# A graph-attention and expert-FFN kernel: VectorE's instructions in another order, with gathers, passes and idle products re-planned

## The chip, the cores and the metric

One NeuronCore of one Trainium2 chip runs the whole kernel. The metric is the device time in microseconds (us) of one execution, inputs in HBM to output in HBM; lower is better.

## The reference, cut to what matters

There are 6250 nodes of 256 features and 106250 edges sorted by destination. A block of graph attention (4 heads of 64) and a block of 8 experts follow each other, each behind a layernorm and each with a residual:

```python
ft = (layernorm(x) @ W).reshape(n, H, OUT)
e = leaky_relu(e_src[src] + e_dst[dst], 0.2)      # sums of ft * w_att per head
emax = segment_max(e, dst, n)
ex = exp(e - emax[dst])
a = ex / segment_sum(ex, dst, n)[dst] * dist
x = x + segment_sum(ft[src] * a, dst, n)
...
w = softmax(mean(layernorm(x), 0) @ Wr + br)      # over a batch of one: each node's own gates
h = relu(bn(layernorm(x) @ W1 + b1)); h = relu(bn(h @ W2 + b2)); y = h @ Wo + bo
x = x + sum over the 8 experts of y * w
```

## The kernel before, in words

Nodes come in 50 tiles of 125, worked on in 25 pairs. A tile's edges lie in a window of 128 x 18; each pair therefore gathers 36 rows of edges (a row is one indirect DMA of 128 table entries, line 675, issued by GpSimd, "POOL"), and its edges fall into four chunks c = 0 to 3 of nine columns, two for each tile.

After a setup that writes a table with `h W` and `e_src` to HBM, the program runs stages (`over_stages`). A stage works on three pairs at once: the FFN of pair f, the graph part of pair g = f + 1, and the preparation of pair a = f + 2. Stage n below is the one whose FFN is of pair n. Each engine's stage is one `body` with steps s = 0 to 8, and what is done in which step is written in a table of plans (`PLANS`, `STEADY`, lines 101 to 120). Engines meet by semaphores only, so the order that `body` writes for an engine is the order in which that engine's queue runs.

TensorE ("PE") does in step s: layer 1 of expert s (line 830, `bankH<-xT`), then layer 2 of expert s - 1 (line 830, `bankH<-h`), then layer 3 of expert s - 2 (line 859, into `bankY`), wrapping into the stage behind. Around them stand the routing (line 807), the transposes of the edge maxima (`turn_runs`, lines 743 and 744; `turn_carry`, line 749), the edge terms (line 761), the sums over edges (`aggregate`, lines 783 and 784, or 776) and the transposes of the normalised nodes (`turn_x1`, line 799).

VectorE ("DVE") does for the graph part of pair g:

- a pass: `runs` (two copies, line 1358, and two scans, lines 1360 and 1361), PE's `turn_runs`, `carries` (lines 1368 to 1372), PE's `turn_carry`, `logits` (lines 1399 to 1411). The steady plan has one pass for both tiles of the pair; pairs 0 to 4 have two, one for each tile.
- `edge_sum` (line 1377), and after ScalarE's exponentials `weigh` (line 1416) and the products of a chunk, `messages` (line 1423, in place in `gath`).
- the chunk for PE's fast path: ScalarE ("ACT") rounds it to `msg_hi` (`keep_high`, line 994), VectorE takes the rest, `msg_lo` (`low_part`, line 1429), and `aggregate` multiplies both by the chunk's one-hot matrix (`make_onehot`, line 1384). There is one buffer of `msg_hi` and `msg_lo`. Chunks that a plan does not list in `low` are summed by slower direct products (line 776).
- `residual` of each tile (lines 1435 to 1449) and `norm1` (lines 1453 and 1455).

Beside these it does for pair f the gates (`gates`, lines 1462 to 1467; `gates_sum`, lines 1472 to 1481) and, for each expert, the gated sum `add_y` (line 1498) that empties `bankY`; PE's next layer 3 waits for it (`y_added`). For pair a it does `place`, `make_onehot_t` (line 1392) and the one-hot matrices.

POOL's gathers are paced so that they do not run ahead at will: a row waits for a semaphore of a PE step. The first pairs (n < `DENSE`) follow a written list (`early`, made from `full`), the later ones the table `BEHIND`, starting at step `FROM` of the stage three before.

In the first pair only, PE fills waits with products that nobody reads (`stay_busy`, line 791).

Of the kernel before, what the change touches and what calls it, by code (L numbers as in the profile page):

```python
# [36 lines left out]
FROM = 6  # L37
# [49 lines left out]
class Plan:  # L87
# [7 lines left out]
    def __init__(self, sums, place=1, bounds=3, new=1, rows=3, onehots=None, residuals=None, products=None, passes=(), low=()):  # L95
        self.sums, self.place, self.bounds, self.new, self.rows, self.onehots = sums, place, bounds, new, rows, onehots
        self.residuals, self.passes, self.low, self.turn = residuals, passes, low, 7
        self.products = products or {s - 1: chunks for s, chunks in sums.items()}
# [15 lines left out]
PLANS = {0: Plan({2: (0,), 3: (1,), 5: (2,), 6: (3,)}, place=2, new=5, rows=5, onehots={3: (0, 1), 7: (2, 3)},
                 residuals={3: (0,), 6: (1,)}, passes=((0, (0,)), (3, (1,)))),
         1: Plan({3: (0,), 4: (1,), 6: (2, 3)}, new=6, rows=6, onehots={4: (0,), 6: (1,), 7: (2, 3)},
                 residuals={6: (0, 1)}, passes=((1, (0,)), (4, (1,)))),
         2: Plan(FOUR, new=5, rows=5, onehots=NEXT, residuals={5: (0,), 6: (1,)},
                 products={1: (0,), 2: (1,), 4: (2,), 5: (3,)}, passes=((0, (0,)), (3, (1,))), low=(0, 1, 3)),
         3: Plan(FOUR, new=5, rows=5, onehots=NEXT, residuals={5: (0,), 6: (1,)},  # L120
                 products={1: (0,), 2: (1,), 4: (2,), 5: (3,)}, passes=((0, (0,)), (3, (1,))), low=(0, 1, 3)),
         4: Plan(FOUR, new=4, rows=4, onehots=NEXT, residuals={5: (0,), 6: (1,)},
                 products={1: (0,), 2: (1,), 3: (2,), 4: (3,)}, passes=((0, (0,)), (2, (1,))), low=ALL),
         5: Plan(FOUR, new=3, onehots=NEXT, residuals={5: (0,), 6: (1,)}, passes=((1, (0, 1)),), low=(1, 2, 3))}

# [48 lines left out]
def gnn_ffn_kernel(nc, x, src, dst, dist, W, att_src, att_dst, Wr, br, W1, b1, g1, be1, m1, v1, W2, b2, g2, be2,  # L174
# [10 lines left out]
    with ExitStack() as ctx:  # L185
# [352 lines left out]
        def _(pool):  # L538
# [81 lines left out]
            def stage(f, behind):  # L620
# [9 lines left out]
            DENSE = 9  # L630
            full = ((2, 1, 1, 0), (1, 2, 1, 0), (2, 1, 2, 0), (3, 1, 2, 1), (1, 1, 2, 1), (1, 1, 2, 1), (1, 1, 2, 1), (2, 1, 2, 0))
# [4 lines left out]
                *stage(1, ((2, 1, 2, 0), (1, 2, 1, 0), (2, 1, 2, 0), (3, 1, 2, 1), (1, 1, 2, 1), (1, 1, 3, 1), (1, 1, 2, 1), (2, 1, 2, 0))),  # L636
# [45 lines left out]
        def _(pe):  # L682
# [191 lines left out]
            def body(f, g, a):  # L874
# [3 lines left out]
                for s in range(EX + 1):  # L878
# [206 lines left out]
        def _(dve):  # L1085
# [309 lines left out]
            def logits(g, k):  # L1395
# [9 lines left out]
                dve.wait_ge(ed_ready, g.n + 1)  # L1405
                own.did(dve.tensor_tensor(z[:].rearrange("p k (s t) -> p k s t", s=SEG), logit[:, :, :, 0:TE],
# [119 lines left out]
            def body(f, g, a):  # L1526
                plan = plan_of(g)
                for s in range(EX + 1):
                    run = f is not None and s < EX
                    if g is not None and not g.begins(1) and s == 0:  # L1530
                        edge_sum(g)
                    for k, tiles in plan.ends(s):
                        carries(g, k)
                        logits(g, k)
# [29 lines left out]
                    if g is not None:  # L1564
                        for u in plan.residuals.get(s, ()):
                            if u == 1:
                                residual(g, u)
                        if s == max(plan.residuals):
                            norm1(g, 0)
                            norm1(g, 1)  # L1570
                    if a is not None and s == plan.rows:
                        row_bounds(a)
                    for k, tiles in plan.ends(s):
                        weigh(g, k, tiles)
                        for c in plan.products.get(s, ()):
# [27 lines left out]
```

## Time and profile before

| what | us |
|---|---|
| median of 3 runs | 1655.62 |
| lowest and highest of them | 1654.14, 1664.69 |
| the profiled execution | 1653.05 |
| its span (first to last instruction) | 1651.3 |

Of the span PE was busy 1505.1 us (91%), VectorE 1227.9 (74%), POOL 1017.8 (62%) and ScalarE 743.2 (45%). Setup and pair 0 take the first 165 us; then come 25 stages, of which those from 9 to 22 repeat one pattern. The rows shown further down are read like this: a timeline row has its start in us from the span's start, its duration, the engine, the source line, the operation, what it writes and reads, and how many such instructions follow each other; in brackets stands how long the engine had been idle before it, and whose result ended that. "issue" there means that the profile shows nobody who released it.

### The profile page before, as it was taken

The page shows a single profiled execution, that of the slowest core. Times are in us where ns is not written, and L with a number is a line of the kernel's source. Part 1 is how long each engine was busy: PE and PEld are TensorE (multiplying, and loading weights), DVE is VectorE, ACT ScalarE, POOL GpSimd, SP SyncE. Part 2 cuts the span into 40 slices and gives each one's busy share as a digit, 9 for nine tenths or more (in the row PEclk, how much of TensorE's full clock was granted, in tenths as well). Part 3 has the DMA queues.
Part 4 walks back from the last instruction along what each step waited for, and adds up shares of the span by engine and source line. Part 5 has one row for each costly group of instructions (what it writes and reads, how often), then busy time and mean ns, then how long its engine had stood idle before and what let it go on. Part 6 is the DMA issues. An engine that isn't in the chain of part 4 may idle for free.

```text
span 1651.3 us, 24122 instructions
## 1 busy us (share of the span) xinstructions
PE 1505.1 (91%) x8458; PEld 1305.4 (79%) x8458; DVE 1227.9 (74%) x2301; ACT 743.2 (45%) x1292; POOL 1017.8 (62%) x951
## 2 busy tenths in 40 slices
PE   6827999989999999999999999999999999999998
PEld 4726887778778888888887888878888888788887
DVE  7736587778677787887877878778787887877751
ACT  3500344344344554455544455445454544545453
POOL 3166666767677767667766766766766776676000
PEclk9958999999999999999999999999999999999999
DMA  8776344343443434344343343434334334333000
GB/s 225 191 201 190 110 126 127 93 129 92 131 116 101 130 110 111 106 124 109 103 124 101 105 125 108 122 100 115 108 104 121 105 105 123 107 106 99 24 1 13
DMA packets 106070, 187.50 MB, mean 114 GB/s; under 512 B 38357, under 2 KB 70490, under 8 KB 105919
## 3 DMA queue, kind: packets, MB, share of 16 engines
q0 software_dynamic: 44688, 123.13, 27.7%
q1 hardware_dynamic: 60701, 62.29, 12.9%
q8 instruction: 69, 1.13, 0.3%
q10 hardware_dynamic: 560, 0.52, 0.2%
q14 instruction: 52, 0.43, 0.1%
HBM read 172.72 MB, written 14.42 MB: 113 GB/s over the span
## 4 chain that ended last, share of the span: by engine, by line
PE 66%; DVE 14%; issue 10%; ACT 5%; another core or an unknown queue 2%; DMA 2%; POOL 0%; SPq 0%; ACTq 0%; DVEq 0%
PE bankH L830 31%; PE bankY L859 15%; PE bankE L783 4%; PE bankE L784 4%; PE bankB L761 3%; PE bankE L776 3%; DVE msg_lo L1429 2%; DVE gath L1423 2%; ACT msg_hi L994 2%; DMA table<-gath 2%; ACT h L1022 2%; DVE x L1498 2%; DVE onehot L1384 1%; ACT L1012 1%
## 5 line engine op out<-in xcount | busy, mean ns | idle before, releaser
L675 POOL DMA_INDIRECT gath<-table,src_win x900 | 997.4, 1108 | 466.7 <-issue 216.8
L1022 ACT ACTIVATE h<-bankH,bn_shift,bn_scale 128x250 f32<-128x250 f32 x800 | 400.6, 555 | 434.6 <-PE bankH L830 332.6
L859 PE MATMUL bankY<-wo,h 128*125 128x256 f32 x1600 | 379.9, 380 | 10.5 <-issue 9.4
L830 PE MATMUL bankH<-h,w 128*128 128x250 f32 x1600 | 384.1, 383 | 2.5 <-ACT h L1022 2.5
L830 PE MATMUL bankH<-xT,w 128*128 128x250 f32 x1600 | 372.7, 375 | 4.4 <-issue 3.0
L859 PEld LDWEIGHTS bankY<-wo,h 128*125 128x125 f32 x1600 | 295.1, 188 | 58.3 <-issue 17.0
L830 PEld LDWEIGHTS bankH<-h,w 128*128 128x128 f32 x1600 | 298.7, 192 | 38.2 <-issue 3.1
L830 PEld LDWEIGHTS bankH<-xT,w 128*128 128x128 f32 x1600 | 296.2, 191 | 37.4 <-issue 5.5
L1429 DVE TENSOR_TENSOR msg_lo<-gath,msg_hi 128x2340 fp32r<-128x2340 f32 x89 | 231.0, 2595 | 105.4 <-issue 56.3
L994 ACT ACTIVATE msg_hi<-gath 128x2340 fp32r<-128x2340 f32 x89 | 191.7, 2154 | 194.4 <-PE bankE L784 106.6
L1498 DVE SCALAR_TENSOR_TENSOR x<-bankY,gate,x 125x256 f32<-125x256 f32 x400 | 174.1, 477 | 129.1 <-PE bankY L859 102.0
L1423 DVE TENSOR_TENSOR gath<-gath,bankC 128x2304 f32<-128x2304 f32 x100 | 254.2, 2547 | 0.4
L783 PE MATMUL bankE<-msg_hi,onehot 128*125 128x260 f32 x801 | 208.7, 297 | 39.4 <-DVE msg_lo L1429 30.7
L783 PEld LDWEIGHTS bankE<-msg_hi,onehot 128*125 128x125 f32 x801 | 150.6, 188 | 62.1 <-issue 61.4
L784 PE MATMUL bankE<-msg_lo,onehot 128*125 128x260 f32 x801 | 199.3, 285 | 0.0
L784 PEld LDWEIGHTS bankE<-msg_lo,onehot 128*125 128x125 f32 x801 | 151.2, 189 | 0.7
L1384 DVE TENSOR_TENSOR onehot<-iota,bankC 128x1125 fp32r<-128x1125 f32 x100 | 130.8, 1313 | 1.2 <-PE bankE L776 1.2
L761 PE MATMUL bankB<-edst_parts,onehot_t 125*128 125x12 bf16 x900 | 59.4, 209 | 32.0 <-issue 29.9
L761 PEld LDWEIGHTS bankB<-edst_parts,onehot_t 125*128 125x128 bf16 x900 | 59.2, 165 | 33.1 <-issue 30.2
L1004 ACT ACTIVATE std<-mv,eps_ln 125x1 f32<-125x1 f32 x50 | 14.7, 295 | 134.8 <-DVE mv L1449 97.4
L1392 DVE TENSOR_SCALAR onehot_t<-onehot_t,node_low 125x2304 bf16<-125x2304 bf16 x50 | 41.2, 826 | 23.3 <-issue 20.0
L776 PE MATMUL bankE<-gath,onehot 128*125 128x260 f32 x198 | 46.9, 393 | 2.3 <-DVE gath L1423 1.2
(190 smaller groups left out, 999.5 us busy)
## 6 DMA issues: line engine op xcount, KB each, us to landing
onehot_t<-dst_low SPq DMA_DIRECT2D x48, 576.0 KB
gath<-table,src_win POOLq DMA_INDIRECT x900
x_res<-in_x SPq DMA_DIRECT2D x25, 250.0 KB
out<-x SPq DMA_DIRECT2D x25, 250.0 KB
table<-gath SPq DMA_DIRECT2D x25, 227.5 KB
w<-in_L_ffn_W SPq DMA_DIRECT2D x8, 512.0 KB
gath<-in_x SPq DMA_DIRECT2D x5, 672.0 KB
wo<-in_L_ffn_Wo SPq DMA_DIRECT2D x4, 512.0 KB
```

The costliest lines, as they stand in the source:

```text
L675: pool.indirect_dma_start(gath[:, g.slot(u), t, :], None, table, bass.IndirectOffsetOnAxis(src_win[:, g.win, u, t:t + 1], 0)).then_inc(row ...
L761: mm = pe.matmul(bankB[:, 0:PARTS * SEG * TE].rearrange("p (k s t) -> p k s t", k=PARTS, t=TE)[:, :, u * H:(u + 1) * H, t], onehot_t[0:NT, ...
L783: pe.matmul(bankE[u][0:NT, 0:ROW], onehot[:, c, t, :], msg_hi[:, t, :], start=(cols + t == 0), stop=False)
L784: mm = pe.matmul(bankE[u][0:NT, 0:ROW], onehot[:, c, t, :], msg_lo[:, t, :], start=False, stop=(cols + t == TE - 1))
L830: mm = pe.matmul(target[:, hc * 2 * NT:(hc + 1) * 2 * NT], weights[:, e * KC + c, hc * P:(hc + 1) * P], operand(c), start=(c == 0), stop=( ...
L859: mm = pe.matmul(bankY[0:NT, u * D:(u + 1) * D], h2[:, e % 2, c, u, :], wo[:, e * KC + c, :], start=(c == 0), stop=(c == KC - 1))
L994: act.activation(msg_hi[:], gath[:, g.slot(c // 2), cols:cols + TC, :], ACT.Copy).then_inc(hi_ready, 1)
L1022: ins = act.activation(target[:, e % 2, hc, :, :].rearrange("p u n -> p (u n)"), source[:, hc * 2 * NT:(hc + 1) * 2 * NT], ACT.Relu, bias= ...
L1384: dve.tensor_tensor(onehot[:, c, :, :], iota[:].unsqueeze(1).broadcast_to([P, TC, NT]), rel[:, a.par, u, cols:cols + TC].unsqueeze(2).broa ...
L1423: dve.tensor_tensor(rows, rows, wgt[:, u * TE + cols:u * TE + cols + TC, :].unsqueeze(3).broadcast_to([P, TC, H, DH]), ALU.mult).then_inc( ...
L1429: dve.tensor_tensor(msg_lo[:], whole, msg_hi[:].bitcast(F32), ALU.subtract).then_inc(lo_ready, 1)
L1498: ins = dve.scalar_tensor_tensor(acc[:, u, :], bankY[0:NT, u * D:(u + 1) * D], gate[0:NT, f.par, u, e:e + 1], acc[:, u, :], ALU.mult, ALU.add)
```

## The change

Nothing that is computed changes. VectorE's `body` is written in another order: in step 0 `runs` stands ahead of `edge_sum`; `logits` stands behind `low_part` and not directly behind `carries`; `add_y` stands ahead of `residual` and of the one-hots; both residuals of the steady plan are in step 6 (they were in 5 and 6), and the one-hots of chunks 2 and 3 both in step 7 (they were in 6 and 7). The plans give pairs 4 and 5 one plan and pairs 6 to 9 two passes, at steps 0 and 1, in place of one, and put pair 0's second half one step later. POOL's list runs to pair 10 (`DENSE` 11 for 9) with 38 rows a stage for 40, and `FROM` is 7. `stay_busy` gets 14 products for 8 after chunk 3, and 4 more behind `turn_x1`. Lines from 640 on are some 6 to 9 higher in the kernel after.

```diff
-FROM = 6
+FROM = 7
...
-NEXT = {4: (0,), 5: (1,), 6: (2,), 7: (3,)}
+NEXT = {4: (0,), 5: (1,), 7: (2, 3)}
...
-STEADY = Plan(FOUR, new=2, onehots=NEXT, residuals={5: (0,), 6: (1,)}, passes=((0, (0, 1)),), low=ALL)
...
+STEADY = Plan(FOUR, new=2, onehots=NEXT, residuals={6: (0, 1)}, passes=((0, (0, 1)),), low=ALL)
...
+for n in (6, 7, 8, 9):
+    PLANS[n] = Plan(FOUR, new=3, onehots=NEXT, residuals={6: (0, 1)}, passes=((0, (0,)), (1, (1,))), low=ALL)
...
-            DENSE = 9
...
+            DENSE = 11
...
                 mm.then_inc(xT_done, 1)
+                stay_busy(g, 4)
...
                             if c % 2:
-                                stay_busy(g, 8)
+                                stay_busy(g, 8 if c < 2 else 14)
...
-                    if g is not None and not g.begins(1) and s == 0:
-                        edge_sum(g)
+                    if s == 0:
+                        for k, tiles in plan.begins(s):
+                            runs(g, k, tiles)
+                        if g is not None and not g.begins(1):
+                            edge_sum(g)
                     for k, tiles in plan.ends(s):
                         carries(g, k)
-                        logits(g, k)
...
                         if c in plan.low:
                             low_part(g, c)
+                    for k, tiles in plan.ends(s):
+                        logits(g, k)
...
+                    if run and (s >= 2 or not f.begins(1)):
+                        add_y(*before(f, s, 2))
+                    if 0 in plan.residuals.get(s, ()):
+                        residual(g, 0)
                     if a is not None:
                         for c in plan.onehots.get(s, ()):
                             make_onehot(a, c)
-                    for k, tiles in plan.begins(s):
-                        runs(g, k, tiles)
-                    if run and (s >= 2 or not f.begins(1)):
-                        add_y(*before(f, s, 2))
```

Three places of VectorE's queue show the move. The first is steps 5 and 6 of a steady stage, before; `x1<-bankY` is an expert sum, `rden` to `mv` a residual:

```order
L1429 TENSOR_TENSOR msg_lo<-gath,msg_hi 128x2340 [waits hi_ready]
L1423 TENSOR_TENSOR gath<-gath,bankC 128x9x256
L1435 TENSOR_SCALAR rden<-bankE0 125x4 [waits x_in1,agg_done]
L1437 RECIPROCAL rden<-rden 125x4 [waits dve_step]
L1441 TENSOR_TENSOR x1<-bankE0,rden 125x256 [waits out_stored1,dve_step]
L1445 TENSOR_TENSOR x1<-x1,x_res 125x256 [waits dve_step]
L1447 BN_STATS stats<-x1 125x6 [waits dve_step]
L1449 BN_AGGR mv<-stats 125x2 [waits dve_step]
L1384 TENSOR_TENSOR onehot<-iota,bankC 128x1125 [waits agg_done]
L1498 SCALAR_TENSOR_TENSOR x1<-bankY,gate,x1 125x256 [waits y_added,y_done]
L1498 SCALAR_TENSOR_TENSOR x1<-bankY,gate,x1 125x256
L1429 TENSOR_TENSOR msg_lo<-gath,msg_hi 128x2340 [waits hi_ready]
```

The same place after:

```order
L1438 TENSOR_TENSOR msg_lo<-gath,msg_hi 128x2340 [waits hi_ready]
L1432 TENSOR_TENSOR gath<-gath,bankC 128x9x256
L1507 SCALAR_TENSOR_TENSOR x1<-bankY,gate,x1 125x256 [waits y_added,y_done]
L1507 SCALAR_TENSOR_TENSOR x1<-bankY,gate,x1 125x256
L1391 TENSOR_TENSOR onehot<-iota,bankC 128x1125 [waits agg_done]
L1438 TENSOR_TENSOR msg_lo<-gath,msg_hi 128x2340 [waits hi_ready]
L1507 SCALAR_TENSOR_TENSOR x1<-bankY,gate,x1 125x256 [waits y_added,y_done]
L1507 SCALAR_TENSOR_TENSOR x1<-bankY,gate,x1 125x256
L1444 TENSOR_SCALAR rden<-bankE0 125x4 [waits x_in0,agg_done]
```

The first residual has left its place between the products of chunk 3 and the expert sum, and stands behind the next low part and the next expert sum.

The second place is VectorE from step 7 of a steady stage into step 0 of the one behind, before; `ed` is the edge sum, `logit_r` to `rsub` the gates:

```order
L1384 TENSOR_TENSOR onehot<-iota,bankC 128x1125 [waits agg_done]
L1498 SCALAR_TENSOR_TENSOR x1<-bankY,gate,x1 125x256 [waits y_added,y_done]
L1498 SCALAR_TENSOR_TENSOR x1<-bankY,gate,x1 125x256
L1377 TENSOR_REDUCE ed<-bankB 128x144 [waits edge_done]
L1462 TENSOR_TENSOR logit_r<-bankA,br_all 125x16 [waits route_done]
L1465 TENSOR_REDUCE rmax<-logit_r 125x2 [waits dve_step]
```

The same place after:

```order
L1507 SCALAR_TENSOR_TENSOR x1<-bankY,gate,x1 125x256 [waits y_added,y_done]
L1507 SCALAR_TENSOR_TENSOR x1<-bankY,gate,x1 125x256
L1391 TENSOR_TENSOR onehot<-iota,bankC 128x1125 [waits agg_done] x2
L1365 COPY logit<-gath 128x4x18 [waits rows_in2]
L1365 COPY logit<-gath 128x4x18 [waits rows_in3]
L1367 SCALAR_TENSOR_TENSOR prefix<-reset,logit 128x152 [waits dve_step]
L1368 SCALAR_TENSOR_TENSOR suffix<-reset,logit 128x152
L1384 TENSOR_REDUCE ed<-bankB 128x144 [waits edge_done]
L1471 TENSOR_TENSOR logit_r<-bankA,br_all 125x16 [waits route_done]
```

The expert sum now stands ahead of two one-hots, and the maxima (`logit` to `suffix`) ahead of the edge sum and the gates, which they followed.

The third place is VectorE at step 3 of stage 3 (graph part of pair 4), where the second pass ends and the first chunk is due, before:

```order
L1368 TENSOR_TENSOR row_max<-bankC,row_new 8x254 [waits runs_turned]
L1371 SCALAR_TENSOR_TENSOR row_max<-row_reset,row_max 8x128 [waits dve_step]
L1372 SCALAR_TENSOR_TENSOR row_max<-row_reset,row_max 8x128
L1399 TENSOR_TENSOR prefix<-prefix,bankC 128x8x2 [waits carry_back]
L1401 SCALAR_TENSOR_TENSOR suffix<-reset,prefix 128x152 [waits dve_step]
L1403 SCALAR_TENSOR_TENSOR logit<-reset,suffix 128x152 [waits dve_step]
L1406 TENSOR_TENSOR z<-logit,ed 128x288 [waits ed_ready,dve_step]
L1409 SCALAR_TENSOR_TENSOR z<-z 128x288 [waits dve_step]
L1411 TENSOR_TENSOR z<-z 128x144 [waits dve_step]
L1429 TENSOR_TENSOR msg_lo<-gath,msg_hi 128x2340 [waits hi_ready]
```

The same place after:

```order
L1375 TENSOR_TENSOR row_max<-bankC,row_new 8x254 [waits runs_turned]
L1378 SCALAR_TENSOR_TENSOR row_max<-row_reset,row_max 8x128 [waits dve_step]
L1379 SCALAR_TENSOR_TENSOR row_max<-row_reset,row_max 8x128
L1438 TENSOR_TENSOR msg_lo<-gath,msg_hi 128x2340 [waits hi_ready]
L1406 TENSOR_TENSOR prefix<-prefix,bankC 128x8x2 [waits carry_back]
```

The low part stands between `carries` and `logits`, and no longer behind both.

## Rows read from the trace of the kernel before

**Rows 1.** Stretches: length, busy us (instructions) by engine, PEclk, DMA share, GB/s

```profile
224.35:352.09 127.74, 117.88 (x654) 101.83 (x653) 97.84 (x184) 53.70 (x90) 88.36 (x83) 0.99 0.43 117
352.09:478.81 126.72, 116.80 (x650) 100.92 (x649) 95.43 (x173) 55.54 (x91) 90.05 (x81) 0.97 0.40 112
478.81:717.55 238.74, 226.41 (x1290) 197.54 (x1289) 188.13 (x325) 116.09 (x184) 167.77 (x150) 0.99 0.41 112
717.55:1544.60 827.05, 783.33 (x4510) 682.91 (x4508) 656.64 (x1134) 407.13 (x644) 561.85 (x496) 1.00 0.40 109
```

**Rows 2.** Waits of PE in stages 9 to 22 (717.55 to 1544.60): total, times, longest

```profile
PE bankE L783 <- DVE msg_lo L1429: 21.5, 17, 2.8
PE bankC L743 <- DVE suffix L1361: 7.9, 13, 0.7
PE bankY L859 <- issue: 7.3, 13, 0.6
PE bankE L783 <- issue: 5.4, 10, 0.5
```

**Rows 3.** Timeline of PE, steps 5 and 6 of stage 10

```profile
816.94 0.36 PE L783 MATMUL bankE<-msg_hi,onehot 128*125 128x260 f32 x1 [1.33 <-DVE msg_lo L1429]
...
823.29 1.96 PE L859 MATMUL bankY<-wo,h 128*125 128x256 f32 x8 [0.56 <-issue]
825.79 0.36 PE L783 MATMUL bankE<-msg_hi,onehot 128*125 128x260 f32 x1 [0.54 <-issue]
```

**Rows 4.** Timeline of VectorE, steps 5 and 6 of stage 10

```profile
819.18 0.15 DVE L1435 TENSOR_SCALAR rden<-bankE 125x4 f32<-125x4 f32 x1
...
821.06 1.30 DVE L1384 TENSOR_TENSOR onehot<-iota,bankC 128x1125 fp32r<-128x1125 f32 x1
...
823.06 2.59 DVE L1429 TENSOR_TENSOR msg_lo<-gath,msg_hi 128x2340 fp32r<-128x2340 f32 x1
```

**Rows 5.** Timeline of PE, steps 0 and 1 of stage 10

```profile
778.94 1.89 PE L859 MATMUL bankY<-wo,h 128*125 128x256 f32 x8
781.43 0.28 PE L743 MATMUL bankC<-ident,prefix 128*8 128x128 f32 x1 [0.60 <-DVE suffix L1361]
...
781.66 1.86 PE L830 MATMUL bankH<-xT,w 128*128 128x250 f32 x8
783.44 0.28 PE L749 MATMUL bankC<-ident,row_max 8*128 8x8 f32 x2
```

**Rows 6.** Timeline of VectorE, steps 0 and 1 of stage 10

```profile
774.89 0.87 DVE L1498 SCALAR_TENSOR_TENSOR x<-bankY,gate,x 125x256 f32<-125x256 f32 x2 [1.32 <-issue]
775.68 0.59 DVE L1377 TENSOR_REDUCE ed<-bankB 128x144 f32<-128x432 f32 x1
777.35 0.17 DVE L1462 TENSOR_TENSOR logit_r<-bankA,br_all 125x16 f32<-125x16 f32 x1 [1.07 <-issue]
...
777.86 0.81 DVE L1392 TENSOR_SCALAR onehot_t<-onehot_t,node_low 125x2304 bf16<-125x2304 bf16 x1
779.21 0.17 DVE L1472 TENSOR_REDUCE rsum<-rexp 125x2 f32<-125x16 f32 x1 [0.54 <-ACT rexp L1012]
...
780.15 0.35 DVE L1358 COPY logit<-gath 128x72 f32<-128x72 f32 x2
...
781.29 0.85 DVE L1498 SCALAR_TENSOR_TENSOR x<-bankY,gate,x 125x256 f32<-125x256 f32 x2
782.06 0.40 DVE L1368 TENSOR_TENSOR row_max<-bankC,row_new 8x254 f32<-8x254 f32 x1
```

**Rows 7.** Timeline of PE in stage 2, behind a wait

```profile
309.92 3.60 PE L830 MATMUL bankH<-h,w 128*128 128x250 f32 x8
```

**Rows 8.** Timeline of PE ahead of stage 0

```profile
162.25 0.65 PE L799 MATMUL bankA<-ident,xn 125*128 125x125 f32 x4 [1.42 <-DVE xn L1455]
```

**Rows 9.** Timeline of ScalarE, step 5 of stage 10

```profile
812.02 2.15 ACT L994 ACTIVATE msg_hi<-gath 128x2340 fp32r<-128x2340 f32 x1 [2.80 <-PE bankE L784]
```

**Rows 10.** Timeline of POOL, step 7 of stage 10

```profile
829.28 1.07 POOL L675 DMA_INDIRECT gath<-table,src_win  x1 [0.30 <-issue]
```

More of the change, by code:

```diff
@@ L87, with __init__ @@
 class Plan:
-    def __init__(self, sums, place=1, bounds=3, new=1, rows=3, onehots=None, residuals=None, products=None, passes=(), low=()):
+    def __init__(self, sums, place=1, bounds=3, new=1, rows=3, onehots=None, residuals=None, products=None, passes=(), low=(), turn=7):
         self.sums, self.place, self.bounds, self.new, self.rows, self.onehots = sums, place, bounds, new, rows, onehots
-        self.residuals, self.passes, self.low, self.turn = residuals, passes, low, 7
+        self.residuals, self.passes, self.low, self.turn = residuals, passes, low, turn
         self.products = products or {s - 1: chunks for s, chunks in sums.items()}
@@ L106, in ends, with weighs @@
         return self.begins(s - 1)
+    def weighs(self, s):
+        if not self.ends(s) or self.begins(s):
+            return []
+        return (self.ends(s - 1) if self.begins(s - 1) else []) + self.ends(s)
 ALL = tuple(range(CHUNKS))
 FOUR = {3: (0,), 4: (1,), 5: (2,), 6: (3,)}
-NEXT = {4: (0,), 5: (1,), 6: (2,), 7: (3,)}
-NONE = Plan({})
-STEADY = Plan(FOUR, new=2, onehots=NEXT, residuals={5: (0,), 6: (1,)}, passes=((0, (0, 1)),), low=ALL)
[L114 to L124, printed above, removed]
@@ new lines @@
+NEXT = {4: (0,), 5: (1,), 7: (2, 3)}
+SPLIT = {1: (0,), 2: (1,), 4: (2,), 5: (3,)}
+NONE = Plan({}, onehots={}, residuals={})
+STEADY = Plan(FOUR, new=2, onehots=NEXT, residuals={6: (0, 1)}, passes=((0, (0, 1)),), low=ALL)
+PLANS = {0: Plan({2: (0,), 3: (1,), 6: (2,), 7: (3,)}, place=2, new=6, rows=6, onehots={3: (0, 1), 8: (2, 3)},
+                 residuals={3: (0,), 7: (1,)}, passes=((0, (0,)), (4, (1,))), turn=8),
+         1: Plan({3: (0,), 4: (1,), 6: (2, 3)}, new=6, rows=6, onehots={6: (0, 1), 7: (2, 3)},
+                 residuals={6: (0, 1)}, passes=((1, (0,)), (4, (1,))))}
@@ L127, in plan_of @@
+for n in (2, 3):
+    PLANS[n] = Plan(FOUR, new=5, rows=5, onehots=NEXT, residuals={6: (0, 1)}, products=SPLIT, passes=((0, (0,)), (3, (1,))), low=(0, 1, 3))
+for n in (4, 5):
+    PLANS[n] = Plan(FOUR, new=4, rows=4, onehots=NEXT, residuals={6: (0, 1)}, products={1: (0, 1), 4: (2,), 5: (3,)}, passes=((0, (0,)), (2, (1,))), low=ALL)
+for n in (6, 7, 8, 9):
+    PLANS[n] = Plan(FOUR, new=3, onehots=NEXT, residuals={6: (0, 1)}, passes=((0, (0,)), (1, (1,))), low=ALL)
 def plan_of(g):
@@ L1543, in body @@
                             low_part(g, c)
+                    for k, tiles in plan.ends(s):
+                        logits(g, k)
+                    if a is not None and s == plan.place:
+                        place(a)
+                    if s > 0:
+                        for k, tiles in plan.begins(s):
+                            runs(g, k, tiles)
                     if run and s == 2:
@@ L1559, in body @@
                             make_onehot(a, c)
[L1560 to L1570 removed]
+                    if 1 in plan.residuals.get(s, ()):
+                        residual(g, 1)
+                        norm1(g, 0)
+                        norm1(g, 1)
                     if a is not None and s == plan.rows:
                         row_bounds(a)
[L1573 removed]
+                    for k, tiles in plan.weighs(s):
                         weigh(g, k, tiles)
+                    if plan.ends(s):
                         for c in plan.products.get(s, ()):
```

12 lines of the change are left out of this document (4 added, 8 removed).

## The prediction

> **What bounds the kernel now.** I read the stretches first: they give each group of stages its length and PE's share of it. In stages 9 to 22, which are alike, PE is busy 783.33 of 827.05 us, so 43.7 us are idle, 3.1 in each of 14 stages; stages 1 and 2 have 9.86 idle of 127.74, stages 3 and 4 have 9.92 of 126.72, stages 5 to 8 have 12.33 of 238.74 [rows 1]. VectorE is busy 407 to 657 of the 827, POOL 562: neither is full. The reader is to see that PE is the bound and that only its idle time can be won; if all of it went in stages 1 to 22, that would be 75.8 us.
>
> Second, the waits of PE, which say for whom it stands idle. In stages 9 to 22 the first chunk sum after a low part takes 21.5 us in 17 waits, the maxima's transpose 7.9 in 13, the third layer (for the expert sum that frees its bank) 7.3 in 13, and chunk sums with no releaser shown 5.4 in 10 [rows 2]. Nearly all are waits for VectorE, so its order, more than its load, sets the end.
>
> Third, one steady stage, instruction by instruction. In step 6 PE waits 0.56 for the expert sum and 0.54 for the low part of chunk 3 [rows 3], because VectorE first does a residual (819.18 to 821.06, 1.88 us) and a one-hot, then the sum, then the low part at 823.06 [rows 4]. In step 0 PE waits 0.60 for the maxima [rows 5], which VectorE starts at 780.15, behind edge sum, gates and a one-hot transpose [rows 6].
>
> **The change part by part.** The sums are made against the profiled execution, 1653.05 us; the median of the runs is 2.57 above it, and I add that at the end.
>
> *Steps 5 to 7, steady stages.* The residual leaves its place. The expert sum then starts some 1.9 us earlier, before PE asks for it at 822.7, and the low part of chunk 3 is ready when PE asks, so the waits of 0.56 and 0.54 go. A wait costs PE some 0.16 more than its figure: without one, an instruction starts 0.17 before the modelled end of the last (781.66 + 1.86 = 783.52, the next starts at 783.44 [rows 5]; elsewhere a little more). That is -1.42. What is late next: the two residuals now run one behind the other, 2 x 1.88, behind the last chunk sum, and two norms behind these, while PE reaches the transposes of step 7 1.42 us earlier. Walked through, they miss each other by 0.3; bounds 0 and 1.4. I take 0.3: net -1.1.
>
> *Step 7 into step 0.* Here the order costs something. The last expert sums end VectorE's wait at 774.89 and the next row begins at 775.68; a row's time to its successor is some 0.1 below its duration. Before, the wait ahead of them (1.32) lay behind a one-hot; now both one-hots stand behind the sums. From 775.68: two one-hots of 1.2, 778.1; maxima 1.14, 779.3; edge sum 0.5, 779.8; gates 0.5, 780.3; one-hot transpose 0.7, 781.0; gates' second half 0.94, 781.9; expert sum 0.77, 782.7; carries, three of 0.40 with the third's latency, 783.9 [rows 4, 6]. PE, freed of its wait, does the transposes at 778.94 + 1.89 - 0.17 = 780.66 (781.43 before) and asks for the carries 2.01 later (783.44 - 781.43), at 782.67 [rows 5]. So the maxima's wait goes (-0.77 in start), and a new wait of 1.3 stands at line 749. Behind the waiting transpose PE's whole queue stands, layer 2 first, and ScalarE with it. Net +0.5, bounds 0 (the one-hots overlap the bank's wait after all) and +1.8 (a gate row, an exponential or the sum comes late as well). Together a steady stage gains 0.6; 14 of them 8.4.
>
> *Step 5.* The largest wait stays, I take it. ScalarE starts chunk 2's high part only after 2.80 us, released by the sum of chunk 1 [rows 9], and so the low part comes late and PE waits 1.33 [rows 3]. The change doesn't touch what is ahead of it.
>
> *Stages 1 and 2.* The second passes' `logits` stand in front of the low part, and residuals in front of expert sums. With the new order I expect the listed waits to go and the new wait at the head to come in both: -9.86 + 2 x 1.3 = -7.3. One more thing goes with the wait: in stage 2 eight layer-2 products take 3.60 us [rows 7], where eight take 1.86 [rows 5], -1.7. Together -9.0. Bounds: -11.6 (no new wait) and 0.
>
> *Stages 3 and 4.* PEclk is 0.97 there [rows 1], and 9.92 idle. Pair 4's second pass keeps its place behind two products, so its wait largely stays, and the new head wait comes twice; what the low part ahead of `logits` gives is left: -2. Bounds -7 and +3.
>
> *Stages 5 to 8.* A second pass in each costs VectorE copies, scans and carries again (1.14 + 1.2 [rows 6]) and the logits, about as long (an estimate from the same rows). VectorE has room (188 busy of 239 [rows 1]), the place is the crowded head. The gain of step 6 against this: 0, bounds -3 and +6.
>
> *Start and gathers.* The idle products fill a wait of 1.42 [rows 8]; four more may overrun the next by 0.4: +0.4. Gathers come a step later. The row that PE's fourth chunk sum paces starts at 829.28 and ends at 830.35 [rows 10]; the maxima that need it would start 59.1 (827.05 / 14) after 778.1, at 837.2. That leaves 6.8 us for its landing, which these rows don't show: cost nothing, and the third rival if it does.
>
> Sum: -8.4 - 9.0 - 2 + 0 + 0.4 = -19.0, 1634.0 for the profiled execution, 1636.6 for the median.
>
> *A rule that speaks against it.* The rows: in stage 2, behind a wait, layer 2 ran at half the pace [rows 7], and yet over stages 9 to 22, with a wait of some 1.3 in nearly each, the granted clock was 1.00 [rows 1, 2], the upper of the two levels (2.4 GHz). The Trainium skill, page "TensorE: Matmul & The Clock Gate", Part 1, section "What's actually happening", says that the throttled state is the default and that activity releases it; an idle engine falls to 1.2 GHz. By that rule a new wait in each stage could bring the clock down each time; by the rows waits of this length mostly don't. It is the fourth rival.
>
> **The rivals.**
>
> First, the head gives back what step 6 gains (chance 0.22). For it: VectorE's chain from 775.68 to 783.9 has no slack, and each row that is late shifts the carries. Against: nothing in it waits by my walk. At +1.1 for the head the steady stages give 0, and stages 1 and 2 some -6: 1650.
>
> Second, the late signal goes too (0.15). The 2.80 of rows 9 has no cause that I can name; another rhythm of the queues may end it. Against: nothing ahead of it moves much. 14 x (1.33 + 0.16) = 20.9 less: 1616.
>
> Third, slower: rows come late (0.13). The place is the maxima, which now lead step 0 and hold edge sum, gates and carries behind them, so PE at line 749 too, one for one. For it: rows are released a step later, and pairs up to 10 on 38 rows a stage for 40. Against: the 6.8 us. The change starts to lose when rows are 0.95 us late over 20 stages (3 to 22), 19.0 / 20, and is 1% slower from 1.8 us; at 2.2 us late it is 1681.
>
> Fourth, PE's clock falls behind the new wait (0.05): 14 x (3.60 - 1.86) = 24.4 more, 1661.
>
> That the order isn't what it says is excluded: it stands in the queue.
>
> **How the numbers follow.** The forecast, 1637 (0.45), runs from 1628 to 1647 by the bounds of the parts. One per cent is about what a measurement of this kernel tells from no change: faster means below 1639.1, slower above 1672.2. Of the forecast's 0.45, 0.33 lies below 1639.1; the second rival adds 0.15: faster 0.48. The rest of the forecast 0.12, the first rival 0.22, the fourth 0.04 and 0.02 of the third: same 0.40. What is left of the third and fourth: slower 0.12. The range for 8 in 10 reaches to the second rival below and to the fourth above: 1614 to 1661.
>
> **What would show it.** Right: line 859's wait in step 6 gone in stages 9 to 22, line 743's gone, a new wait of 1.3 at line 749 (its line after) in each, the wait of 1.3 in step 5 still there, stages of 58.5 us; stages 1 and 2 together 119 us. Wrong: VectorE waiting for gathered rows at the maxima (third rival), a wait at 749 over 1.9 (first), msg_lo's wait below 0.5 (second), PEclk below 0.98 in stages 9 to 22 (fourth).

## The result, and the profile after

The kernel after takes 1716.32 us (median of 10 runs, 1707.71 to 1727.8) where the kernel before, timed beside it, takes 1664.89: the ratio is 1.0323 (95% interval 1.0286 to 1.0359). It is slower; the forecast was 1637, 1.1% faster. The runs of this study fell on different chips, on which the kernel before took between 1631 and 1665 us, so a ratio is always against the kernel before on the same chip. The ratios are those of the fast runs of both kernels, and differ by up to 0.4% from the quotients of the medians beside them.

The same four stretches as in [rows 1], of the kernel after (stages 1 and 2, 3 and 4, 5 to 8, 9 to 22; a stage is counted from its routing products):

```profile
226.84:352.43 125.59, 119.05 (x653) 103.44 (x652) 97.44 (x184) 54.11 (x90) 87.33 (x79) 0.97 0.41 114
352.43:488.68 136.25, 123.16 (x653) 104.48 (x652) 100.98 (x184) 57.62 (x92) 86.15 (x77) 0.92 0.37 100
488.68:748.53 259.85, 234.48 (x1305) 200.00 (x1304) 204.18 (x366) 115.03 (x184) 178.55 (x151) 0.97 0.38 106
748.53:1606.02 857.49, 792.49 (x4509) 689.51 (x4508) 662.36 (x1138) 404.62 (x644) 575.79 (x502) 0.99 0.39 106
```

The span grew by 61.1 us (1712.4 against 1651.3): 9.5 in stages 3 and 4, 21.1 in 5 to 8, 30.4 in 9 to 22; what comes ahead of stage 3 and behind stage 22 cancels to 0.1 us. In the last of these 21.3 is PE's idle time (65.0 against 43.7) and 9.2 its busy time at a lower clock, for the same products. PE's waits in stages 9 to 22, to be set beside [rows 2]:

```profile
PE bankE L789 <- DVE msg_lo L1438: 25.3, 14, 2.8
PE bankC L755 <- DVE row_max L1379: 21.6, 14, 2.6
PE bankH L837 <- issue: 6.9, 8, 2.0
PE bankH L837 <- ACT xT L1015: 5.2, 6, 2.0
PE bankC L749 <- DVE suffix L1368: 3.9, 4, 1.4
```

The third layer's wait for the expert sum (7.3 before) is gone, as forecast, and the wait for the carries (L755) has come, 1.5 in each stage for a forecast 1.3. The low part's wait in step 5 (L789) stays, 25.3 for 21.5. New and not forecast is the third and fourth row: all but 0.8 us of it is layer 1 of the next stage, which waits for the transposed nodes `xT`. One boundary, from stage 8 into 9, shows why. PE first, then ScalarE, VectorE and POOL:

```profile
743.13 0.59 PE L805 MATMUL bankA<-ident,xn 125*128 125x125 f32 x4
743.56 1.89 PE L866 MATMUL bankY<-wo,h 128*125 128x256 f32 x8
746.77 1.93 PE L837 MATMUL bankH<-xT,w 128*128 128x250 f32 x8 [1.31 <-issue]
...
754.32 0.28 PE L749 MATMUL bankC<-ident,prefix 128*8 128x128 f32 x1 [1.33 <-DVE suffix L1368]
...
758.84 0.29 PE L755 MATMUL bankC<-ident,row_max 8*128 8x8 f32 x2 [2.44 <-DVE row_max L1379]
```

```profile
746.03 0.59 ACT L1015 ACTIVATE xT<-bankA 128x500 f32<-128x500 f32 x1 [2.94 <-remote]
```

```profile
749.66 0.88 DVE L1507 SCALAR_TENSOR_TENSOR x<-bankY,gate,x 125x256 f32<-125x256 f32 x2 [6.70 <-remote]
750.46 2.55 DVE L1391 TENSOR_TENSOR onehot<-iota,bankC 128x1125 fp32r<-128x1125 f32 x2
```

```profile
734.43 3.38 POOL L681 DMA_INDIRECT gath<-table,src_win  x1 [0.30 <-issue]
738.11 0.95 POOL L681 DMA_INDIRECT gath<-table,src_win  x1 [0.30 <-issue]
...
746.91 0.95 POOL L681 DMA_INDIRECT gath<-table,src_win  x1 [0.30 <-issue]
749.90 0.95 POOL L681 DMA_INDIRECT gath<-table,src_win  x1 [2.05 <-remote]
```

PE's transposes end at 743.72, and ScalarE, which waits for nothing else, starts on them at 746.03: 2.3 us late. Layer 3 ends at 745.45, and VectorE, idle for 6.70 us, starts the sum at 749.66: 4.2 us late. The word "remote" says that the profile matched the releaser's event to no instruction; PE's events stand at 746.01 and 749.64, 0.02 us ahead of these two starts. Meanwhile POOL issues eight gathers 1.25 us apart, from 738.11 to 747.9, and the two one-hots stand behind the sum that waits.

### The profile page after: what moved, and what is told of

Its sections match the earlier page's. It is cut to its first block, busy times and chain, and to the rows that moved or that the text cites. A ratio compares the mean times of both kernels' runs of the same rounds, so it can differ in the third digit from the quotient of the medians.

```text
span 1712.4 us, 24300 instructions
## 1 busy us (share of the span) xinstructions
PE 1531.8 (89%) x8498; PEld 1320.6 (77%) x8498; DVE 1255.2 (73%) x2357; ACT 742.1 (43%) x1293; POOL 1039.2 (61%) x951
## 4 chain that ended last, share of the span: by engine, by line
PE 53%; DVE 24%; issue 8%; another core or an unknown queue 7%; ACT 4%; DMA 3%; SPq 1%; POOL 0%; ACTq 0%; DVEq 0%
PE bankH L837 25%; PE bankY L866 13%; DVE onehot L1391 4%; DVE x L1507 4%; PE bankE L789 4%; PE bankE L790 3%; DVE msg_lo L1438 3%; DVE gath L1432 2%; PE bankE L782 2%; PE bankB L767 2%; DMA table<-gath 2%; ACT h L1029 2%; ACT msg_hi L1001 1%; DVE onehot_t L1399 1%
## 5 line engine op out<-in xcount | busy, mean ns | idle before, releaser
L681 POOL DMA_INDIRECT gath<-table,src_win x900 | 1018.9, 1132 | 517.5 <-issue 227.4
L837 PE MATMUL bankH<-h,w 128*128 128x250 f32 x1600 | 396.8, 391 | 5.4 <-issue 2.1
L837 PE MATMUL bankH<-xT,w 128*128 128x250 f32 x1600 | 379.1, 380 | 21.4 <-issue 13.7
L837 PEld LDWEIGHTS bankH<-xT,w 128*128 128x128 f32 x1600 | 298.5, 193 | 60.5 <-issue 28.2
L837 PEld LDWEIGHTS bankH<-h,w 128*128 128x128 f32 x1600 | 302.6, 195 | 50.9 <-issue 15.5
L866 PEld LDWEIGHTS bankY<-wo,h 128*125 128x125 f32 x1600 | 300.1, 190 | 49.8 <-issue 6.4
L789 PE MATMUL bankE<-msg_hi,onehot 128*125 128x260 f32 x810 | 212.9, 299 | 32.2 <-DVE msg_lo L1438 32.2
L790 PE MATMUL bankE<-msg_lo,onehot 128*125 128x260 f32 x810 | 203.5, 287 | 0.0
L789 PEld LDWEIGHTS bankE<-msg_hi,onehot 128*125 128x125 f32 x810 | 153.4, 189 | 54.0 <-issue 53.1
L767 PE MATMUL bankB<-edst_parts,onehot_t 125*128 125x12 bf16 x900 | 59.3, 209 | 29.8 <-issue 27.7
L767 PEld LDWEIGHTS bankB<-edst_parts,onehot_t 125*128 125x128 bf16 x900 | 59.2, 165 | 30.9 <-issue 27.9
L755 PEld LDWEIGHTS bankC<-ident,row_max 8*128 8x128 f32 x70 | 7.4, 142 | 54.0 <-DVE row_max L1379 52.5
```

Of the source, the lines that this page charges most:

```text
L681: pool.indirect_dma_start(gath[:, g.slot(u), t, :], None, table, bass.IndirectOffsetOnAxis(src_win[:, g.win, u, t:t + 1], 0)).then_inc(row ...
L767: mm = pe.matmul(bankB[:, 0:PARTS * SEG * TE].rearrange("p (k s t) -> p k s t", k=PARTS, t=TE)[:, :, u * H:(u + 1) * H, t], onehot_t[0:NT, ...
L789: pe.matmul(bankE[u][0:NT, 0:ROW], onehot[:, c, t, :], msg_hi[:, t, :], start=(cols + t == 0), stop=False)
L790: mm = pe.matmul(bankE[u][0:NT, 0:ROW], onehot[:, c, t, :], msg_lo[:, t, :], start=False, stop=(cols + t == TE - 1))
L837: mm = pe.matmul(target[:, hc * 2 * NT:(hc + 1) * 2 * NT], weights[:, e * KC + c, hc * P:(hc + 1) * P], operand(c), start=(c == 0), stop=( ...
L866: mm = pe.matmul(bankY[0:NT, u * D:(u + 1) * D], h2[:, e % 2, c, u, :], wo[:, e * KC + c, :], start=(c == 0), stop=(c == KC - 1))
```

## The experiments

Theory 1: PE's semaphore signals come late while POOL issues gathers back to back, and the change brought such a run to the boundary between stages. Theory 2: VectorE's new order is by itself too long there. Theory 3: the second passes of pairs 6 to 9. Lengths in us, from the starts of the routing in each trace; kernels with one number under "chip" ran on one chip beside each other:

| kernel | chip | median, before beside it | ratio (95%) | stages 3-8 | 9-22 |
|---|---|---|---|---|---|
| before | 1 | 1664.89 | | 365.5 | 827.1 |
| after | 1 | 1716.32, 1664.89 | 1.0323 (1.0286-1.0359) | 396.1 | 857.5 |
| a_oldgather | 2 | 1700.83, 1632.19 | 1.0396 (1.0345-1.0446) | 385.2 | 862.4 |
| b_newgather | 2 | 1645.05, 1632.19 | 1.0071 (1.0043-1.0099) | 378.1 | 806.5 |
| half_after | 2 | 1606.43 (one run) | | 363.4 | 797.8 |
| half_before | 2 | 1602.77 (one run) | | 348.3 | 805.1 |
| f_tail | 3 | 1624.81, 1631.76 | 0.9960 (0.9934-0.9986) | 373.3 | 799.0 |
| g_head | 3 | 1714.94, 1631.76 | 1.0497 (1.0459-1.0535) | 392.7 | 868.0 |
| e_even | 3 | 1671.39, 1631.76 | 1.0279 (1.0207-1.0352) | 385.6 | 830.3 |
| before_again | 3 | 1631.76 | | 368.2 | 804.9 |
| m_pause | 4 | 1705.02, 1657.14 | 1.0253 (1.0179-1.0327) | 399.4 | 854.1 |
| h_onehots | 4 | 1675.53, 1657.14 | 1.0124 (1.0042-1.0207) | 380.8 | 836.3 |
| l_tail_onepass | 4 | 1663.33, 1657.14 | 1.0027 (0.9990-1.0063) | 383.4 | 820.7 |
| after_again | 4 | 1714.95 (one run) | | 389.9 | 858.1 |
| n_tail_oldg_onepass | 5 | 1615.12, 1630.64 | 0.9912 (0.9882-0.9941) | 362.2 | 799.2 |
| n_tail_oldg | 5 | 1626.51, 1630.64 | 0.9966 (0.9940-0.9992) | 374.4 | 799.0 |
| i_res5 | 5 | 1679.80, 1630.64 | 1.0289 (1.0252-1.0326) | 382.2 | 848.1 |
| before_again2 | 5 | 1630.64 | | 364.9 | 804.6 |
| j_onehots_back | 6 | 1658.02, 1654.63 | 1.0026 (0.9996-1.0055) | 379.2 | 828.4 |
| after_third | 6 | 1712.80, 1654.63 | 1.0321 (1.0232-1.0409) | 389.3 | 866.2 |

**a_oldgather and b_newgather: POOL's list exchanged.** Each has the other kernel's list:

```diff
-FROM = 7
+FROM = 6
...
-            DENSE = 11
+            DENSE = 9
```

> The kernel after with POOL's gather list, DENSE and FROM of before; everything else as after. Theory 1 (late signals: while POOL issues gathers back to back, PE's semaphore increments arrive late; the change lets gathers run later and in longer unbroken runs, into steps 7 to 1, where they now hold the transposes' and the expert sums' receivers): most of the loss goes, ratio to before 1.00 to 1.01, steady stages 58.5 to 59.5 us. Theory 2 (VectorE's order itself: both residuals and norms behind the last chunk sum, and the chain to the carries, are too long): ratio stays at 1.025 to 1.035, steady stages 60 to 62 us. Theory 3 (the second passes of pairs 6 to 9): ratio about 1.02, with stages 5 to 8 still 65 to 67 us and the later ones near 59.

> The kernel before with POOL's gather list, DENSE and FROM of after; everything else as before. Theory 1: slower than before by 1.5 to 3 per cent, PE's waits on late signals grow. Theory 2: same as before within 0.5 per cent. Theory 3: same as before.

The new order loses with the old list too, and the new list costs the old order 0.7%. Beside before_again, on another chip, that is 378.1 against 368.2 in stages 3 to 8, and only 806.5 against 804.9 in 9 to 22. The list is not the cause of the loss in stages 9 to 22; theory 1 in its first form, by which the list moves the run of gathers, falls.

**half_after and half_before: every second gather left out.** From pair 2 on; the waits for rows are set to the smaller number. Half of the rows then hold old data, so these two show times and not results.

```diff
+                        if t % 2 == 0 or g.n < 2:
                             pool.indirect_dma_start(gath[:, g.slot(u), t, :], None, table,
```

> The kernel after with the gathers of odd columns left out from pair 2 on (half of the rows hold old data), all waits of the pacing kept. Theory 1: PE's signals are on time nearly everywhere, the waits for the transposed nodes at the stage's start vanish, steady stages 56.5 to 58 us. Theory 2: steady stages stay at 60 us or more, since VectorE's order is unchanged.

> The kernel before with the gathers of odd columns left out from pair 2 on (half of the rows hold old data), all waits of the pacing kept. Theory 1: the 1.3 us wait in step 5 (the late signal of chunk 1's sum) goes, steady stages 57.3 to 57.8 us, slower than or equal to those of the kernel after with the same left out. Theory 2: the stage is shorter than that of the kernel after with the same left out by 1 us or more.

In stages 9 to 22 the new order is now 7.3 us shorter than the old one, where a_oldgather took 862.4 on the same chip with all gathers: the loss there needs them. That the two kernels end within 4 us of each other is a balance: in stages 3 to 8 the new order stays 15.1 longer. PE's waits in stages 9 to 22, of half_before and then of half_after, with all that is longer than 1 us in sum:

```profile
PE bankC L744 <- DVE suffix L1362: 9.2, 14, 0.7
PE bankY L860 <- DVE x L1499: 7.8, 14, 0.6
PE bankE L784 <- DVE msg_lo L1430: 7.6, 14, 0.5
```

```profile
PE bankC L756 <- DVE row_max L1380: 16.9, 14, 1.2
PE bankH L838 <- ACT h L1030: 1.9, 12, 0.2
```

The waits of 0.5 to 0.7 for maxima, sum and low part go, one of 1.2 for the carries comes, and the wait in step 5 is in neither, but b_newgather hardly has it on this chip either (its step 5 takes 7.6 us, 9.0 on chip 1). The stage takes 57.0 us (797.8 / 14) against 57.5. Without late signals the change does what was worked out for a steady stage, to 0.1 us (0.5 won for 0.6).

Every trace with all gathers gives the link between the two: for each semaphore event of PE, the number of gathers that POOL had issued in an unbroken row (less than 1.35 us from start to start) when the last product ahead of it that raises this semaphore ended, and by how much the event came after that end (18 traces, stages 0 to 22):

| gathers in the row | signals | over 0.3 us late | mean, us |
|---|---|---|---|
| 0 to 2 | 7895 | 11% | 0.16 |
| 3 or 4 | 3142 | 26% | 0.42 |
| 5 | 667 | 76% | 1.24 |
| 6 | 476 | 68% | 1.51 |
| 7 | 241 | 100% | 1.92 |
| 8 or more | 123 | 100% | 3.4 |

Signals of ScalarE and VectorE come within 0.04 us whatever POOL does. The lateness rises with the count, but the count doesn't settle it. In the kernel after the transposes' signals of stages 9 to 22 come 1.7 us late at 4.2 gathers in the row, both in the mean; in g_head, on another chip, 0.07 late at 5.0. A few products' records can be missing, too, which makes single signals look later than they are.

**f_tail and g_head: one half of the order undone.** f_tail puts steps 5 to 7 back, g_head the head:

```diff
 f_tail
-NEXT = {4: (0,), 5: (1,), 7: (2, 3)}
+NEXT = {4: (0,), 5: (1,), 6: (2,), 7: (3,)}
-residuals={6: (0, 1)}
+residuals={5: (0,), 6: (1,)}
 (and add_y behind the one-hots)
 g_head
-                    if s == 0:
-                        for k, tiles in plan.begins(s):
-                            runs(g, k, tiles)
 (and the same three lines behind gates_sum, ahead of add_y)
```

> The kernel after with VectorE's steps 5 to 7 as before (first residual in step 5, a one-hot in each of steps 6 and 7, the one-hots ahead of the expert sum); the head, passes, gathers, idle products as after. Theory 1 as the runs have left it (PE's signals come late wherever POOL's gathers run unbroken; the shorter steps 5 to 7 leave the unbroken run no time to end before the stage's end, and the route's and the transposes' late signals then hold VectorE in front of the carries): most of the loss in stages 9 to 22 goes, steady stages within 0.7 us of those of before on the same chip, ratio 1.01 to 1.02. Theory 2 (the head's order by itself is too long for the carries): steady stages stay 2 us or more above before, ratio 1.03 or more.

> The kernel after with the head as before (in step 0 the edge sum first, the maxima behind the gates and ahead of the expert sum); steps 5 to 7, passes, gathers, idle products as after. Theory 1: the wait for the late route signal still holds the maxima and with them the carries, steady stages stay 2 us or more above before, ratio 1.03 or more. Theory 2: steady stages within 0.7 us of before, ratio 1.01 to 1.02.

f_tail wins all of the loss back and a little more; stages 9 to 22 take 57.1 us against 57.5 of before_again. Of its waits in stages 9 to 22 the two for the expert sum and the low part stand as before, that for the maxima is gone, and one of 3.6 in all for the carries has come. g_head loses as much as the kernel after or more, though the kernel after wasn't timed on this chip; nearly all that PE waits in its stages 9 to 22 is

```profile
PE bankC L749 <- DVE suffix L1368: 59.7, 14, 4.5
```

So the maxima ahead of the gates are worth having, and the move in steps 5 to 7, from which the forecast took its steady gain, is what loses.

**e_even and m_pause: the same order, gathers paced otherwise.**

```diff
 steady rows in steps 0 to 7:
-4, 3, 4, 7, 5, 5, 5, 3
+5, 4, 4, 6, 5, 4, 4, 4   (e_even)
+5, 6, 5, 8, 5, 4, 2, 1   (m_pause)
```

> The kernel after with the steady pacing more even: 5, 4, 4, 6, 5, 4, 4, 4 rows in steps 0 to 7 for 4, 3, 4, 7, 5, 5, 5, 3, still 36 a stage. Theory 1: POOL's unbroken run ends before step 7, the signals of the transposes and the route come within 0.3 us, steady stages 57.5 to 59 us. Theory 2: no change, 60 to 62 us.

> The kernel after with the steady pacing changed to 5, 6, 5, 8, 5, 4, 2, 1 rows in steps 0 to 7 (still 36), so that POOL's run has an end before the stage's boundary; VectorE's order untouched. Theory 1 (an unbroken run of five or more gathers makes PE's signals late; the change put such a run on the boundary): the route's and the transposes' signals on time in stages 9 to 22, these stages 57 to 58.5 us, time 25 to 40 us below that of the kernel after. Theory 2 (the two one-hots at the head alone make the carries late, whatever POOL does): stages stay at 60 to 62 us.

e_even is between: of the 14 stages eight take 57.0 to 59.0, six 61.2 to 61.5. m_pause shows the mechanism and misses the gain. Its waits in stages 9 to 22:

```profile
PE bankC L755 <- DVE row_max L1379: 16.3, 13, 1.3
PE bankH L837 <- issue: 10.3, 24, 1.8
PE bankE L789 <- DVE msg_lo L1438: 6.5, 6, 3.1
PE bankB L767 <- issue: 6.3, 14, 1.2
PE bankH L837 <- ACT h L1029: 2.7, 8, 1.3
...
PE bankH L837 <- ACT xT L1015: 0.5, 1, 0.5
```

At the boundary the signals are nearly on time (the transposes' 0.25 us late in the mean, 1.7 in the kernel after): the carries' wait is the forecast 1.3, that for `xT` is gone. But the run of gathers, and with it late signals of 3 to 4 us, has moved to steps 2 and 3 (L767, L837), and step 3 takes 12.5 us in the mean for 9.8. The lateness goes where the run goes. Most of these late signals stand at 0 to 4 in the table's count, though POOL pauses little there: an issue of 1.06 us for 0.95 is enough to break a row as it is counted.

**h_onehots, i_res5, j_onehots_back: which part of the move.** h_onehots makes the one-hots of chunks 2 and 3 behind step 6's norms; j_onehots_back makes them in steps 6 and 7 ahead of the expert sum, as before; i_res5 leaves them and puts the first residual back:

```diff
 h_onehots
-NEXT = {4: (0,), 5: (1,), 7: (2, 3)}
+NEXT = {4: (0,), 5: (1,), 6: (2, 3)}
 j_onehots_back
-NEXT = {4: (0,), 5: (1,), 7: (2, 3)}
+NEXT = {4: (0,), 5: (1,), 6: (2,), 7: (3,)}
 i_res5
-residuals={6: (0, 1)}
+residuals={5: (0,), 6: (1,)}
```

> The kernel after with the one-hots of chunks 2 and 3 behind the norms of step 6, ahead of step 7's expert sum; both residuals still in step 6, the expert sum still ahead of the first residual. Theory 1: the head loses 2.5 us of VectorE work, but the signals at the boundary are still late unless the one-hots slow a gather there: stages 57 to 60 us, with the route's signal deciding stage by stage. Theory 2: stages 56 to 57 us in all of 9 to 22, below before.

> The kernel after with the first residual back in step 5 from pair 2 on; the expert sums ahead of the one-hots and both last one-hots in step 7 as after. If the one-hots in step 7 carry the loss at the boundary (they leave POOL unhindered from the low part of step 6 on and stand in front of the maxima), stages 9 to 22 stay at 60 to 62 us; if the residual does, they fall to 57 to 58.5 us.

> The kernel after with only the one-hots back: chunk 2's in step 6, chunk 3's in step 7, each ahead of the expert sum as before; both residuals stay in step 6, behind the expert sum; all else as after. If the two one-hots between the stage's last expert sum and the maxima carry the loss, the wait for the carries in step 1 falls below 0.5 us, the clock keeps its upper level in stages 9 to 22, and these stages are 56.5 to 58 us long on a chip where before takes 57.4, 58 to 59.5 where it takes 59.1. If the residual's move carries it too, the transposes' signal is still late and stages stay above 59.5.

h_onehots, beside after_again on one chip, takes stages 9 to 22 from 858.1 to 836.3 us: the wait for the carries falls from 21.4 to 0.3, those for `xT` (10.0) and in step 5 (28.1) stay. That is inside theory 1's 57 to 60 a stage.

Beside after_third on one chip, j_onehots_back takes stages 9 to 22 from 866.2 to 828.4 us and the kernel to 1.0026. Of PE's waits there the carries' has shrunk from 25.9 to

```profile
PE bankC L755 <- DVE row_max L1379: 7.5, 10, 1.8
```

and the wait for `xT` from 12.5 to 0.7. Another has come in its place,

```profile
PE bankH L837 <- issue: 14.5, 16, 1.0
```

of which 13.8 are in step 7: there layer 2 waits 1.0 a stage for ScalarE, which in one stage stands idle for 4.37 us, to 780.06, until the first residual's statistics let it go on, and a one-hot now stands ahead of that residual. So the residuals' move has a price of its own beside these one-hots. The wait in step 5 stays too (20.8).

i_res5 keeps most of the loss: 848.1 in stages 9 to 22, beside 804.6 of before_again2 on the same chip. One boundary of i_res5, PE and then VectorE:

```profile
844.34 1.89 PE L866 MATMUL bankY<-wo,h 128*125 128x256 f32 x8
...
856.91 0.28 PE L755 MATMUL bankC<-ident,row_max 8*128 8x8 f32 x2 [2.44 <-DVE row_max L1379]
857.13 3.51 PE L837 MATMUL bankH<-h,w 128*128 128x250 f32 x8
```

```profile
847.74 0.88 DVE L1507 SCALAR_TENSOR_TENSOR x<-bankY,gate,x 125x256 f32<-125x256 f32 x2 [4.03 <-PE bankY L866]
848.54 2.55 DVE L1391 TENSOR_TENSOR onehot<-iota,bankC 128x1125 fp32r<-128x1125 f32 x2
```

Here `xT` and the route are on time; only the sum's signal is 1.5 us late (846.23 to 847.74). It and the 2.5 us of one-hots behind it make the wait 2.44, and behind that wait eight layer-2 products take 3.51 us instead of 1.86 [rows 5]; the granted clock from 857.1 to 860.5 is

```profile
857.10:860.50 3.40, 3.40 (x11) 2.56 (x11) 2.81 (x9) 0.00 (x0) 0.00 (x0) 0.54 0.09 29
```

So the one-hots carry the loss at the boundary. Before, one of them filled VectorE's wait for the sum and stood in nobody's way: in before_again2, on the same chip, the same signal comes 1.5 to 1.6 us late in nine of 14 stages, and PE's one wait there, for the maxima, is still 0.6.

**l_tail_onepass, n_tail_oldg, n_tail_oldg_onepass: what is worth keeping.** All have f_tail's steps 5 to 7. "onepass" takes the second passes of pairs 6 to 9 away, "oldg" has POOL's list of before.

```diff
-for n in (6, 7, 8, 9):
-    PLANS[n] = Plan(FOUR, new=3, ...
```

> The kernel after with steps 5 to 7 as before and pairs 6 to 9 in one pass (the steady plan). Both theories: stages 9 to 22 at 57.1 us as without the second part. Stages 5 to 8 fall from 59 to 62 us to 57 to 59 if their rows arrive in time, 1605 to 1615 us, ratio 0.98 to 0.99; if the rows come late the maxima wait for them, and the time is as with two passes or worse.

> As n_tail_oldg_onepass, but pairs 6 to 9 in two passes as in the kernel after. If the second passes cost by themselves, stages 5 to 8 are 2 to 3 us each above those with one pass, 8 to 12 us in all; if they only cost through late rows, no difference beyond 3 us.

> The kernel after with steps 5 to 7 as before, POOL's list, DENSE and FROM of before, and pairs 6 to 9 in one pass: of the change only the head's order, the low parts ahead of the logits, the plans of pairs 0 to 5 and the idle products are left. If gathers and second passes carry the loss of stages 3 to 8, these stages fall to within 10 us of before in sum and the ratio is 0.985 to 0.997; if it is the order in the early stages, they stay 15 to 25 us above and the ratio is 1.00 to 1.01.

On one chip the second passes cost 12.2 us (374.4 against 362.2 in stages 3 to 8; 10.5 of it in stages 5 to 8, where they stand), and they give nothing back. With the new list, one pass was no better than before (chip 4): in stages 5 to 8 of l_tail_onepass VectorE waits 15.1 us for gathered rows at the maxima, in three waits, and its stages 9 to 22 take 58.6 for an expected 57.1, with 20.8 of the low part's wait in step 5. What is left in n_tail_oldg_onepass, the head's order, the low parts ahead of the logits, the plans of pairs 0 to 5 and the idle products, is 0.9% faster than the kernel before: ratio 0.9912 (0.9882 to 0.9941). Its waits in stages 9 to 22:

```profile
PE bankY L864 <- issue: 7.8, 14, 0.6
PE bankE L787 <- DVE msg_lo L1436: 7.0, 13, 0.5
PE bankC L753 <- DVE row_max L1377: 4.1, 12, 0.4
```

The two of step 6 that the change set out from stand as before; the carries' wait is 0.3 a stage.

## Why the prediction was wrong

*Steps 5 to 7, -1.1 a stage.* Right in what it said: L859's wait is gone in the kernel after, and with half of the gathers steps 6 and 7 take 13.4 us together against 14.4. One of its readings is off without harm: the rows that it gives show 0.08 us between a start and the end ahead (783.44 and 783.52), not 0.17; step 6 alone still lost 1.41 with half of the gathers, for 1.42.

*Step 7 into step 0, +0.5.* Right with signals on time: half_after's carries' wait is 1.2 for 1.3. The step that failed is its first line, "the last expert sums end VectorE's wait at 774.89": the walk kept that time for the order after, and took PE's signal to be there when its products end. In [rows 6] it is: they end at 774.85. In the kernel after the sum starts up to 4.2 us behind them, and the one-hots put behind the sum turn its lateness into a wait of PE. From step 7 of one stage to step 1 of the next the kernel after takes 2.7 us more than the kernel before, for a forecast 0.5. What makes the signals there later than before, with the same steady list, isn't shown.

*Step 5, "the change doesn't touch what is ahead of it".* The forecast itself came out, 25.3 for 21.5. But the error behind the other is here. The 2.80 of [rows 9] was seen, had no cause, and was booked as a fixed cost of one place. It is a late signal of PE as well: chunk 1's sum ends at 810.50, the next products keep their pace, and ScalarE, idle, starts 1.5 us behind it, at 812.02.

```profile
810.22 0.28 PE L784 MATMUL bankE<-msg_lo,onehot 128*125 128x260 f32 x1
810.34 1.85 PE L830 MATMUL bankH<-xT,w 128*128 128x250 f32 x8
```

POOL issues here too, each gather 0.30 behind the one ahead. That it is the same thing as at the boundary is likely and not shown: the table's count is only 2 at this place, on chips 3 and 5 the same kernel has no such wait (step 5 takes 7.5 in the mean, on chip 1 9.0), and gathers were left out only on a chip that hardly has it. I read POOL only for whether rows arrive in time, not for what a run of them does to others.

*Stages 3 to 8, -2 and 0.* Measured +9.5 and +21.1. Mis-sized even with signals on time: half_after takes 363.4 there, half_before 348.3, so 15 of the 31 are there with half of the gathers, where few signals are late. The second passes, put at nothing beside the gain of step 6, are 12.2 on chip 5. The walk also counted idle time alone: of the 9.5, 6.4 are PE's busy time (123.16 for 116.80, at a granted clock of 0.92 for 0.97 [rows 1]), of the 21.1, 8.1 (234.48 for 226.41, 0.97 for 0.99). Which wait took the clock down isn't followed up, and how the rest of these stages' loss divides stays open. Stages 1 and 2 gave 2.2 for a forecast 9.0. Stage 0 began 2.3 us earlier for a forecast 0.4 later, and then took 63.8 us for 59.0, of which the forecast had nothing; unchanged it took 58.1 to 63.1 on other chips.

*The rivals.* The third (rows late at the maxima) did not happen from stage 3 on: no wait of VectorE stands at line 1365 there, and one of 4.0 us in stages 1 and 2. The second had the right suspect and the wrong sign: the late signal of step 5 did not go, and others came at a worse place. The fourth came in part: PEclk 0.99 for 1.00 in stages 9 to 22, busy time up by 9.2. I gave it 0.05 on waits of 1.3; waits of 2.4 are another matter, and even they don't always do it: after the 2.44 at 758.84 the next eight products took 1.96. The Trainium skill, page "TensorE: Matmul & The Clock Gate", Part 1, "What's actually happening", says that activity releases the throttle and its lack brings it back; the row of i_res5 agrees (0.54 behind the wait, the lower of the two levels being 0.5), the eight products at 759.05 don't show it.

## What to carry to other kernels

Before a receiver's wait is booked at the sender's recorded end, set the two rows side by side over the stage: where they differ by a microsecond, look for what else runs there, since the lateness moves with it. An instruction that filled an engine's wait for a signal cost nothing here; the same instruction behind that wait lay on the path with all that the signal was late. And undo a bundle of edits part by part: here what is left without the new steps 5 to 7, the new list and the second passes wins 0.9%, and the steps that carried the steady gain of the forecast cost over 3% (ratio 1.0323 with them, 0.9960 in f_tail without, on two chips).

## What the runs showed of the hardware

Of the signals of PE, ScalarE and VectorE, PE's alone come late beside gathers issued every 1.25 us: of those that end behind seven or more in a row all but one are over 0.3 us late, 2.4 us in the mean, and single ones by over 4; with half of the gathers, none of 498 and none of 496 in stages 9 to 22. Products' ends are modelled by the profile, but PE's next products start at their usual pace meanwhile (810.34, 812.03 and 813.72 in the kernel before, eight each). Whether POOL's issuing or the transfers themselves delay the signals stays open, since leaving gathers out takes both away. Why chips differ by 22 us in stages 9 to 22 of one and the same kernel (827.1 and 804.9) was seen as step 5's late signal but not explained.

The issue of a gather takes 0.95 us, and up to 3.4 beside VectorE's low part: in stages 9 to 22 of the kernel after all 55 issues over 1.9 us overlap a low part (two inputs in SBUF), while issues beside products, sums and one-hots (one input in PSUM) stay short; the one-hots, which two expectations took to slow a gather, don't.
